# A four-layer graph network on one core: GpSimd waits behind every sixth indirect DMA of a chunk in the second and fourth layer

## The chip, the cores and the metric

The kernel runs on one core of one Trainium2 chip. A core has five engines, each with its own instruction stream: TensorE (PE, matmuls), VectorE (DVE), ScalarE (ACT), GpSimd (POOL) and SyncE (SP). They meet only through semaphores. GpSimd's indirect DMAs, which read or write rows at addresses held in a tile, and the plain DMAs of SP and ACT are carried out by 16 DMA engines. The metric is the time of one execution on the device in microseconds; the time given is the median of several runs.

## The reference, cut to what matters

Four message-passing layers over the same graph of 12,500 nodes with 32 features and 400,000 edges, which are sorted by destination. Each layer makes a message for every edge from the row of its source node, adds the messages up by destination, adds the input and normalises each row.

```python
x = _layernorm(x + _L0_gnn_ref(x, edge_index, edge_weight1, edge_attr_3, edge_attr_5, L0_gnn_W), axis=-1)
x = _layernorm(x + _L1_gnn_ref(x, edge_attr_2, L1_gnn_weight, edge_index), axis=-1)
x = _layernorm(x + _L2_gnn_ref(x, edge_index, edge_attr_2, ...), axis=-1)
x = _layernorm(x + _L3_gnn_ref(x, edge_weight, edge_attr_3, edge_index, ...), axis=-1)
```

The second layer differs in that its message goes from the destination's row to the source node (`edge_index[0]` is the target of the sum):

```python
xj = x[edge_index[1]]
msg = basis[:, 0:1] * (xj @ w2[0])
for k in range(1, k1 * k2):
    msg = msg + basis[:, k:k + 1] * (xj @ w2[k])
out = jax.ops.segment_sum(msg, edge_index[0], num_segments=n_nodes)
```

The fourth layer mixes each gathered row with spherical harmonics and with 384 weights per edge that a small network (one input, 64 hidden values) makes from the edge's distance.

## The kernel before

All edge stages cut the 3,125 edges of each of 128 partitions into 125 chunks of 25 (T = 25), so one indirect DMA moves one row for each of 128 edges and a chunk has 25 of them. A stage is one chunk ahead of its loop, then 31 turns of a loop over four chunks (k = 1 to 4), written out on every engine. The order of the work on each engine is fixed by hand; the engines are tied by semaphores, of which `dv` counts VectorE's instructions.

**Second layer, spread** (about 4,900 to 10,957 us of the span). For each chunk ScalarE (`scalar_chunk1`, L1336) unpacks the rows and the mask, VectorE (`vector_chunk1`, L645) runs a scan (L700), multiplies the rows with the tent basis (L665), and then goes through seven groups of four edges with TensorE and ScalarE: TensorE turns a group (L1668) and raises `p1_t`, ScalarE copies it out of PSUM (L1362) and raises `p1_x`, TensorE multiplies it with the weights (L1677) and raises `p1_y`, VectorE weighs and sums it (L688 and L691, in `mix`, L681). Between the groups VectorE makes one-hot rows (L564), TensorE counts with them (L1651, L1652) and raises `rk`, and VectorE reads the counts (L677 and L679, in `rank`, L673): this gives every edge its place in an order by source node. The last of VectorE's 41 instructions of a chunk writes the 25 columns of addresses (`adr`, L695 reads next; the last cast is L734). GpSimd (`gpsimd_chunk1`, L1893) waits for that and for ScalarE's `p1_lo`, and scatters the 25 x 128 messages of 33 words to DRAM (L1900), 16 increments of semaphore `sc0` to `sc3` each. The message tiles and the address tiles are four deep: VectorE (L681 ff.) and ScalarE (L1340) wait for the scatters of four chunks earlier. Behind the last chunk GpSimd waits for all scatters and joins a barrier of all five engines; then a fold reads the scattered rows.

**Fourth layer** (about 16,119 to 22,527 us). GpSimd (`gpsimd_chunk3`, L1932) waits for the chunk's 25 columns of indices, which SP loads (`sync_rows3`, L2104), and until VectorE has begun the chunk four earlier; then it gathers 25 x 128 rows of 32 words (L1939) into one of four buffers, on `g3_0` to `g3_3`. SP's index load stands behind its waits for ScalarE's progress (`ac_M`, `ac_h`), so a gather runs two to three chunks ahead of its use. VectorE (`vector_chunk3`, L1056) waits for a chunk's rows in `along(0)` (L1103), in the middle of the chunk before. For each of ten groups of two or three edges TensorE makes the 384 weights (L1758) and raises `pe_r`, and VectorE multiplies (L1078/L1081 for two groups that TensorE sums, L1088/L1091 for the others) and reduces (L1100). TensorE also turns vectors along and back (L1745, `tensor_turn3`). The scan of a chunk is L1158. The first chunk's gather is waited for at the start of the layer.

`held` (L163) raises a counter that nobody waits for; it keeps a wait an instruction of its own. The third layer's gathers (L1979) and the first layer's (L1957) are not touched.

Of the kernel before, what the change touches and what calls it, by code (L numbers as in the profile page):

```python
# [17 lines left out]
T = 25  # L18
# [24 lines left out]
def nth4(i, k):  # L43

    return i + 1 + k // 4
# [21 lines left out]
def gnn_kernel(nc, x, src, dst, ea2, ea3, ea5, ew, ew1, W0, W1, G2, MU, SG, ROOT, BIAS, w1, b1, w2, b2, out):  # L67

    ctx = ExitStack()
    with ctx:  # L70
# [10 lines left out]
        def sem(name):  # L81
            if name not in sems:
                sems[name] = ctx.enter_context(nc.semaphore("m_" + name))
            return sems[name]
# [78 lines left out]
        def held(e):  # L163

            e.sem_inc(idle, 1)
# [475 lines left out]
        def v1(c, name):  # L641

            return c * PER1 + (mk["base1"] + ST[name])
# [396 lines left out]
        def v3(c, name):  # L1040

            return c * PER3 + (mk["base3"] + AT3[name])
# [842 lines left out]
        def gpsimd_ends(e):  # L1885
            e.wait_ge(dv.h, mk["bidx"])
            for j in range(NJ):
                if j > 5:
                    e.wait_ge(dv.h, mk["blk", j - 6])
                e.indirect_dma_start(  # L1890
                    blk[j % 6], None, dblk, bass.IndirectOffsetOnAxis(ap=bidx[:, j:j + 1], axis=0)).then_inc(sem(f"bg{j % 6}"), 16)

        def gpsimd_chunk1(e, c, i, k):  # L1893
            s4 = k % 4
            e.wait_ge(dv.h, v1(c, "adr"))
            held(e)
            e.wait_ge(sem("p1_lo"), c + 1)
            held(e)
            for t in range(T):
                e.indirect_dma_start(  # L1900
                    pay_d, bass.IndirectOffsetOnAxis(ap=S1.adr[s4][:, t:t + 1], axis=0), S1.pay[s4][:, 33 * t:33 * t + 33], None).then_inc(sem(f"sc{s4}"), 16)

        def gpsimd_spread(e):
            barrier(e, "gpsimd")
            gpsimd_chunk1(e, 0, None, 0)
            with e.Fori(0, 31) as i:
                for k in range(1, 5):
                    gpsimd_chunk1(e, i * 4 + k, i, k)
            for s in range(4):
                e.wait_ge(sem(f"sc{s}"), (32 if s == 0 else 31) * 400 + 16)  # L1910
            held(e)
# [20 lines left out]
        def gpsimd_chunk3(e, c, i, k):  # L1932
            s = k % 4
            e.wait_ge(sem(f"ix3_{s}"), nth4(i, k) * 16)
            held(e)
            e.wait_ge(dv.h, v3(c - 4, "mA0"))
            held(e)
            for t in range(T):
                e.indirect_dma_start(  # L1939
                    L3.gb[s][:, t], None, T3_d, bass.IndirectOffsetOnAxis(ap=L3.idx[s][:, t:t + 1], axis=0)).then_inc(sem(f"g3_{s}"), 16)  # L1940

        def gpsimd_edges3(e):
            e.wait_ge(sem("st_t3"), 64)
            held(e)
            gpsimd_chunk3(e, 0, 0, 0)
            with e.Fori(0, 31) as i:
                for k in range(1, 5):
                    gpsimd_chunk3(e, i * 4 + k, i, k)
# [318 lines left out]
```

## Time and profile before

| what | value |
|---|---|
| median of 3 runs | 22680.31 us (22676.0 to 22681.32) |
| the profiled execution, its own time | 22688.15 us |
| its span, first to last instruction | 22686.1 us |
| busy in the span: DVE, POOL, PE, ACT | 12322.6, 13239.1, 7417.8, 3280.5 us |
| granted TensorE clock, mean of the span | 0.640 |

The times of rows are in microseconds from the start of the span. A row of the timeline has the start, the duration, the engine, the line of the kernel, the operation and what it writes and reads; in square brackets stands how long the engine had been idle before it, and what ended that: an instruction, a DMA, "issue" (nothing that the profile shows) or "remote" (a semaphore's update that matches no instruction that was ending then). Matmuls are pipelined, and their ends are modelled. Busy time of POOL in an indirect DMA is the making of the DMA; the move itself follows, and its landing shows in the semaphores.

### The profile page before, as it was taken

The numbers are of one execution on the slowest core, as the hardware profiler recorded it, in microseconds if no ns is written. First come the engines' busy times: TensorE is split into PE (matmuls) and PEld (weight loads), VectorE is DVE, ScalarE is ACT, GpSimd is POOL, SyncE is SP. The second block draws the span as 40 slices with busy tenths as digits, with TensorE's granted clock in tenths as the row PEclk, the third lists the DMA queues.
The fourth block names the chain that finished last, engine by engine and source line by source line (L and its number), as shares of the span: only waits on it lengthen the run. The fifth ranks groups of instructions, "written<-read, shape, count | busy, mean of one in ns | idle before, by whom it ended". The sixth has DMA issues, their size and how long they took to land. (4 is left out here: it accounts for less than half of the span.)

```text
span 22686.1 us, 139122 instructions
## 1 busy us (share of the span) xinstructions
PE 7417.8 (33%) x33487; PEld 5530.3 (24%) x33487; DVE 12322.6 (54%) x15713; ACT 3280.5 (14%) x5336; POOL 13239.1 (58%) x13715
## 2 busy tenths in 40 slices
PE   1000000014344343444410000000366666666665
PEld 0000000003233333333310000000255555555553
DVE  5566666646666666666742222222366666666665
ACT  0000000001111111111520000000111111111111
POOL 7766666655555554555667777777544444444444
PEclk6555555556666666666655555555688878888887
DMA  3222222210000000000322222222111111111111
GB/s 93 82 87 85 86 86 86 86 30 18 18 18 18 18 18 18 18 18 18 142 81 53 52 52 52 53 52 52 33 34 34 35 34 34 34 36 35 34 35 29
DMA packets 744244, 1076.69 MB, mean 47 GB/s; under 512 B 375703, under 2 KB 508493, under 8 KB 731294
## 3 DMA queue, kind: packets, MB, share of 16 engines
q0 software_dynamic: 417376, 477.82, 9.1%
q1 hardware_dynamic: 250851, 398.14, 6.2%
q10 hardware_dynamic: 75736, 197.70, 2.4%
q8 instruction: 88, 1.44, 0.0%
q14 instruction: 193, 1.58, 0.0%
HBM read 684.92 MB, written 389.48 MB: 47 GB/s over the span
## 5 line engine op out<-in xcount | busy, mean ns | idle before, releaser
L1939 POOL DMA_INDIRECT s_arena<-d_t,s_arena x3125 | 2957.8, 947 | 3366.9 <-DVE s_arena L1091 1525.9
L1900 POOL DMA_INDIRECT d_pay<-s_arena x3125 | 3034.9, 971 | 2950.8 <-DVE s_arena L697 1531.8
L1979 POOL DMA_INDIRECT s_arena<-d_t,s_arena x3125 | 3328.6, 1065 | 1106.4 <-issue 1024.4
L1957 POOL DMA_INDIRECT s_arena<-d_t,s_arena x3125 | 3001.8, 961 | 1430.2 <-issue 1368.7
L1758 PE MATMUL psall<-s_w2r,s_arena 128*128 128x384 f32 x4750 | 2154.7, 591 | 1709.8 <-DVE s_arena L1091 832.4
L1651 PE MATMUL psall<-s_arena 128*128 128x500 bf16 x1875 | 937.5, 554 | 5086.5 <-remote 2569.3
L992 DVE TENSOR_TENSOR s_arena<-s_arena,psall 128x2400 f32<-128x2400 f32 x125 | 332.0, 2656 | 3147.1 <-DMA s_arena<-d_t,s_arena 3147.1
L1758 PEld LDWEIGHTS psall<-s_w2r,s_arena 128*128 128x128 f32 x4750 | 1454.4, 321 | 2135.4 <-DVE s_arena L1091 895.3
L1677 PE MATMUL psall<-s_arena 128*128 128x128 f32 x6250 | 1319.5, 373 | 1599.5 <-ACT s_arena L1362 1448.2
L1677 PEld LDWEIGHTS psall<-s_arena 128*128 128x128 f32 x6250 | 1136.0, 271 | 1891.8 <-issue 1436.8
L1651 PEld LDWEIGHTS psall<-s_arena 128*128 128x128 bf16 x1875 | 238.2, 127 | 5541.2 <-remote 2609.6
L1088 DVE TENSOR_TENSOR s_arena<-psall,s_arena 128x512 f32<-128x512 f32 x1000 | 787.6, 788 | 1427.2 <-remote 1330.3
L901 DVE TENSOR_REDUCE s_arena<-s_arena 128x600 f32<-128x4200 f32 x125 | 1027.2, 8218 | 801.2 <-remote 682.9
L1840 PE MATMUL psall<-s_tails,s_mfix 128*128 128x32 f32 x6 | 1.9, 412 | 4408.4 <-POOLq L159 4381.9
L1100 DVE TENSOR_REDUCE s_arena<-s_arena 128x64 f32<-128x1024 f32 x1000 | 1398.9, 1409 | 0.2 <-issue 0.2
L677 DVE TENSOR_TENSOR s_arena<-s_arena,psall 128x625 f32<-128x625 bf16 x625 | 503.5, 806 | 1397.7 <-remote 1291.0
L1362 ACT ACTIVATE s_arena<-psall 128x512 f32<-128x512 f32 x875 | 482.6, 552 | 4874.9 <-remote 2494.9
L1668 PE MATMUL psall<-s_ident,s_arena 128*128 128x128 f32 x3125 | 707.8, 364 | 1291.4 <-DVE s_arena L665 1291.4
L1840 PEld LDWEIGHTS psall<-s_tails,s_mfix 128*128 128x128 f32 x6 | 1.5, 311 | 4409.8 <-issue 4382.2
L564 DVE TENSOR_TENSOR s_arena<-s_arena,psall 128x625 bf16<-128x625 f32 x1250 | 962.2, 802 | 135.4 <-issue 135.4
L688 DVE TENSOR_TENSOR s_arena<-psall,s_arena 128x512 f32<-128x512 f32 x875 | 549.6, 628 | 691.8 <-remote 583.5
L1668 PEld LDWEIGHTS psall<-s_ident,s_arena 128*128 128x128 f32 x3125 | 545.7, 194 | 1314.5 <-issue 1314.5
(303 smaller groups left out, 17110.0 us busy)
## 6 DMA issues: line engine op xcount, KB each, us to landing
s_arena<-d_t,s_arena POOLq DMA_INDIRECT x9375
d_scan<-s_arena ACTq DMA_DIRECT2D x375, 400.0 KB
s_arena<-d_ew SPq DMA_DIRECT2D x126, 800.0 KB
s_arena<-d_pay SPq DMA_DIRECT2D x33, 1650.0 KB, 6.8
d_inj<-s_agg SPq DMA_DIRECT2D x125, 400.0 KB
s_arena<-d_inj SPq DMA_DIRECT2D x125, 400.0 KB
d_pay<-s_arena POOLq DMA_INDIRECT x3125
d_fold<-s_arena ACTq DMA_DIRECT2D x33, 1250.0 KB, 4.9
```

What stands on the lines that cost most here:

```text
L564: return e.tensor_tensor(O[sl], h5[:, :, bass.ds(n, 1)].to_broadcast([P, 5, 125]), iob, ALU.is_equal)
L901: e.tensor_reduce(S[:, :, 8:32], w7.rearrange("p m t c -> p t c m"), AX.X, ALU.add)
L1088: e.tensor_tensor(pr[:, :, 0:256].rearrange("p t (b v) -> p t b v", v=16), Rg[:, :, 0:256].rearrange("p t (b v) -> p t b v", v=16), L3.G[s ...
L1100: e.tensor_reduce(L3.sums[s2][:, t0:t0 + n].rearrange("p t c -> p (t c)"), prod(g).rearrange("p t (b v) -> p (t b) v", v=16), AX.X, ALU.ad ...
L1651: e.matmul(R5s[:, 0:4], lhsT, rhs[:, 0:4], start=start, stop=True, skip_group_check=True)
L1668: m = e.transpose(ps[6][:, 128 * t:128 * t + 128], S1.xb[:, 128 * (t0 + t):128 * (t0 + t) + 128], ident[:, :])
L1677: m = e.matmul(ps[2 + yb][:, 128 * t:128 * t + 128], S1.xT[yb][:, 128 * t:128 * t + 128], S1.wt, start=True, stop=True)
L1758: m = e.matmul(ps[BANK[g] + t][:, 0:384], hv_[:, :, t0 + t], L3.w2v if g in ONPE else w2r[:, :], start=True, stop=True)
L1900: e.indirect_dma_start(pay_d, bass.IndirectOffsetOnAxis(ap=S1.adr[s4][:, t:t + 1], axis=0), S1.pay[s4][:, 33 * t:33 * t + 33], None).then_ ...
L1939: e.indirect_dma_start(L3.gb[s][:, t], None, T3_d, bass.IndirectOffsetOnAxis(ap=L3.idx[s][:, t:t + 1], axis=0)).then_inc(sem(f"g3_{s}"), 16)
L1957: e.indirect_dma_start(L0.gb[s][:, t * 128:(t + 1) * 128], None, T0_d, bass.IndirectOffsetOnAxis(ap=L0.idx[s][:, t:t + 1], axis=0)).then_i ...
L1979: e.indirect_dma_start(L2.gb[k][:, t * 96:(t + 1) * 96], None, T2_d, bass.IndirectOffsetOnAxis(ap=L2.idx[k][:, t:t + 1], axis=0)).then_inc ...
```

## The change

A helper `few_out` is added and called behind each of the 25 indirect DMAs of a chunk in the second and in the fourth layer. Behind the 6th, 12th, 18th and 24th it waits until the semaphore of the chunk has all the increments of what was issued on it so far, and then raises the idle counter. Nothing else changes: no DMA, buffer or other wait.

```diff
+        FEW = 6
+
+        def few_out(e, name, before, t):
+
+            if t % FEW == FEW - 1 and t < T - 1:
+                e.wait_ge(sem(name), before + 16 * (t + 1))
+                held(e)
+
         def gpsimd_chunk1(e, c, i, k):
...
             for t in range(T):
                 e.indirect_dma_start(
                     pay_d, bass.IndirectOffsetOnAxis(ap=S1.adr[s4][:, t:t + 1], axis=0), S1.pay[s4][:, 33 * t:33 * t + 33], None).then_inc(sem(f"sc{s4}"), 16)
+                few_out(e, f"sc{s4}", (0 if i is None else i * 400) + (416 if k == 4 else 16), t)
...
             for t in range(T):
                 e.indirect_dma_start(
                     L3.gb[s][:, t], None, T3_d, bass.IndirectOffsetOnAxis(ap=L3.idx[s][:, t:t + 1], axis=0)).then_inc(sem(f"g3_{s}"), 16)
+                few_out(e, f"g3_{s}", (nth4(i, k) - 1) * 400, t)
```

## Rows read from the trace of the kernel before

**Rows 1.** Windows over both layers: length, then busy time of each engine, granted clock, DMA share, GB/s.

```profile
5016.00:10957.00 5941.00, 2401.90 (x11780) 1829.11 (x11780) 3654.63 (x5082) 912.98 (x1609) 3034.90 (x3125) 0.65 0.07 18
16119.00:22426.00 6307.00, 4227.80 (x12966) 3198.77 (x12966) 3869.72 (x4283) 1171.61 (x1713) 2957.85 (x3125) 0.81 0.15 34
```

**Rows 2.** Groups of POOL: busy, mean ns, idle before; then each line's first and last start.

```profile
L1900 POOL DMA_INDIRECT d_pay<-s_arena x3125 | 3034.9, 971 | 2950.8 <-DVE s_arena L697 1531.8 <-issue 915.2 <-DVE s_arena L734 503.8
L1939 POOL DMA_INDIRECT s_arena<-d_t,s_arena x3125 | 2957.8, 947 | 3366.9 <-DVE s_arena L1091 1525.9 <-issue 915.3 <-DMA s_arena<-in_src 536.4
...
L1900 POOL DMA_INDIRECT d_pay<-s_arena x3125: 967/972/987, 5016.3 to 10955.4; - x196
...
L1939 POOL DMA_INDIRECT s_arena<-d_t,s_arena x3125: 942/947/2387, 16119.6 to 22424.2; - x196
```

**Rows 3.** Waits of the second layer, 5,016 to 10,956 us: total, times, longest.

```profile
DVE s_arena L677 <- remote: 1291.0, 226, 12.1
DVE s_arena L688 <- remote: 583.5, 123, 9.5
```

**Rows 4.** Waits of the fourth layer, 16,119 to 22,426 us.

```profile
DVE s_arena L1088 <- remote: 1330.3, 165, 14.3
DVE s_agg L1078 <- remote: 786.8, 101, 14.1
```

**Rows 5.** Timeline of the second layer, one chunk at 8,014 us.

```profile
8023.35 0.81 DVE L677 TENSOR_TENSOR s_arena<-s_arena,psall 128x625 f32<-128x625 bf16 x1 [0.17 <-PE psall L1652]
...
8028.06 0.60 PE L1668 MATMUL psall<-s_ident,s_arena 128*128 128x128 f32 x4
...
8039.83 0.60 ACT L1362 ACTIVATE s_arena<-psall 128x512 f32<-128x512 f32 x1 [13.22 <-remote]
...
8044.61 0.97 POOL L1900 DMA_INDIRECT d_pay<-s_arena  x1 [0.30 <-issue]
8047.65 0.81 DVE L677 TENSOR_TENSOR s_arena<-s_arena,psall 128x625 f32<-128x625 bf16 x1 [11.43 <-remote]
...
8051.77 1.06 PE L1668 MATMUL psall<-s_ident,s_arena 128*128 128x128 f32 x4
...
8052.94 0.60 ACT L1362 ACTIVATE s_arena<-psall 128x512 f32<-128x512 f32 x1 [3.17 <-PE psall L1668]
```

**Rows 6.** Timeline of VectorE: the scans of the second layer's first three chunks.

```profile
4985.34 1.89 DVE L700 TENSOR_TENSOR_SCAN s_arena<-psall,s_arena 128x832 f32<-128x832 f32 x1 [1.88 <-issue]
...
5016.00 1.89 DVE L700 TENSOR_TENSOR_SCAN s_arena<-psall,s_arena 128x832 f32<-128x832 f32 x1
...
5061.58 1.89 DVE L700 TENSOR_TENSOR_SCAN s_arena<-psall,s_arena 128x832 f32<-128x832 f32 x1
```

**Rows 7.** Timeline of the fourth layer, the end of one chunk's gather.

```profile
17024.32 1.51 PE L1745 MATMUL psall<-s_ta,s_ident 128*128 128x312 f32 x4
...
17030.41 0.95 POOL L1939 DMA_INDIRECT s_arena<-d_t,s_arena  x1 [0.31 <-issue]
17035.10 0.69 DVE L1088 TENSOR_TENSOR s_arena<-psall,s_arena 128x512 f32<-128x512 f32 x1 [13.66 <-remote]
```

**Rows 8.** Timeline: the fourth layer's last gather, and two scans behind it.

```profile
22424.18 0.94 POOL L1939 DMA_INDIRECT s_arena<-d_t,s_arena  x1 [0.30 <-issue]
...
22439.09 1.88 DVE L1158 TENSOR_TENSOR_SCAN s_arena<-s_arena 128x832 f32<-128x832 f32 x1
...
22470.63 1.88 DVE L1158 TENSOR_TENSOR_SCAN s_arena<-s_arena 128x832 f32<-128x832 f32 x1
```

**Rows 9.** Timeline: VectorE's last address and the scatter that it releases.

```profile
10923.58 0.18 DVE L734 CAST s_arena<-s_arena 128x25 uint32<-128x25 f32 x1
10924.73 0.97 POOL L1900 DMA_INDIRECT d_pay<-s_arena  x1 [16.55 <-DVE s_arena L734]
```

**Rows 10.** DMA issues of the whole run: count, KB where known, median us from issue to landing.

```profile
s_arena<-in_src SPq DMA_DIRECT2D x375, 12.5 KB, 5.5
...
d_scan<-s_frow,s_fe POOLq DMA_INDIRECT x3, 2.2
```

## The prediction

> **What bounds the kernel now.** I read the windows over the two layers that change, then GpSimd's groups, the list of waits in each layer, and the timeline where those waits end. The second layer takes 5,941 us for 125 chunks, 47.5 us a chunk, the fourth 6,307 us, 50.5 us a chunk; in neither is an engine busy for two thirds of the time [rows 1]. So each is bound by waits. GpSimd makes one indirect DMA every 1.28 us (0.971 busy, 0.30 idle) in the second layer and every 1.25 us in the fourth, hence a burst of 31.9 or 31.3 us a chunk, and then idles 16 to 20 us until VectorE or an index load lets it go on [rows 2]. By this alone its waits would be free.
>
> VectorE's waits say something else. Those that end with "remote" take 1,875 us in the second layer and 2,117 us in the fourth, 15 and 17 us a chunk [rows 3, 4]. The timeline shows where they lie. TensorE's four transposes are over at 8028.66; ScalarE, which needs their semaphore to copy them out of PSUM, starts 11.2 us later, and VectorE's L677 waits 11.4 us, until 8047.65, for counts that TensorE had made by then. The last scatter of the burst was made at 8044.61 to 8045.58. Behind the burst the same pair is quick: the transposes end at 8052.83 and ScalarE starts 0.11 us later. Early in the burst it is quick too: L677 at 8023.35, 9.4 us after the burst's start (8044.61 less 24 x 1.277), waited 0.17 us [rows 5]. The fourth layer shows the same: TensorE's last work ends at 17025.83, the last gather is made at 17030.41, and VectorE gets on at 17035.10 [rows 7]. **My reading:** once about eight or more indirect DMAs of a burst have gone out, TensorE's updates of semaphores reach the others late, until the burst has landed. Two stretches without a burst bear it out. Before the first scatter (5016.3, rows 2) the second layer's chunk takes 30.7 us from scan to scan, the next one, beside a burst, 45.6 us [rows 6]. Behind the last gather (22424.2) a chunk of the fourth layer takes 31.5 us [rows 8].
>
> The Trainium skill, "TensorE: Matmul & The Clock Gate", "The cost: per-tile semaphore tail", says that increments by matmuls serialise and cost 26.3 ns each. By that rule an update would be a matter of tens of ns, 11 us could not be its delay, and the change would only add waits (the third rival, 22,720). The trace agrees behind the burst (0.11 us) and disagrees inside it; I go by the rows.
>
> **The change part by part.**
>
> *The waits.* Four per chunk, 125 chunks, two layers: 1,000 waits. Queued behind each are the next six DMAs of the chunk and then those of the next chunk. What a wait costs GpSimd is not in the trace. Nearest is a lone indirect DMA that lands 2.2 us after its issue [rows 10], and the restart: VectorE's last cast ends at 10923.76, the scatter that it releases starts at 10924.73, 0.97 us [rows 9]. So the next DMA starts 2.2 + 0.97 = 3.2 us behind the sixth instead of 1.28: I take 1.9 us a wait. It cannot be below 0.7 (the sixth must at least be made, 0.97 + 0.97 - 1.28); at the other end stands the index load's 5.5 us to landing [rows 10], 5.2 us a wait. I take 1.9 because a lone indirect DMA is the nearest kind; 1.4 to 2.6 goes into the range. The semaphore's sum in a register and the raise of the idle counter belong to GpSimd's sequencer, which has the sixth DMA's time for them: nothing.
>
> *GpSimd's chunk.* Second layer 31.9 + 4 x 1.9 = 39.5 us, fourth 31.3 + 7.6 = 38.9 us. Today 16 to 20 us of idle time a chunk would cover the 7.6 us; if TensorE's updates come promptly that cover is gone and GpSimd is the bound.
>
> *What gets out of the way.* A group of six is made in 7.7 us, and everything has landed before the seventh starts; the delays begin later than 9.4 us into a burst [rows 5]. So I expect them to vanish, and VectorE's chunk to need 30.7 and 31.5 us [rows 6, 8], less than GpSimd's. VectorE then runs ahead until it waits for buffers four chunks back (second layer) or for rows (fourth): late next is the indirect DMA itself. It would take over 8 us of remaining delay a chunk to change this sum.
>
> *Sum.* Second layer, first scatter to the end: 5,940 us now, 125 x 39.5 = 4,938 then: -1,002. Fourth, first gather to last: 6,306 now, 125 x 38.9 = 4,862 then: -1,443. The tail behind the last gather holds two and a half chunks today and would hold one and a half: about -30. Together -2,475 against the profiled execution's 22,688, that is 20,213; the median of the runs lies 8 us lower, so **20,200 us**. At 1.4 us a wait it is 19,700, at 2.6 us 20,900. The lone burst ends are in this: the barrier behind the second layer and the first gather of the fourth each come 7.6 us later. The index loads of SP stay ahead, since a gather begins two to three chunks before its use. First and third layer, fold and ends are not touched.
>
> **The rivals.**
>
> 1. *Part of the delay stays.* The flush behind a burst took 2 to 4 us from the last DMA's making (8045.58 to 8047.65, 17031.36 to 17035.10 [rows 5, 7]), and a wait gives about 2.2 us between making and making. If a backlog carries over from group to group, each chunk could keep half of its 15 to 17 us and reach 42 to 46 us with GpSimd's own slots: some 250 chunks x 3 to 8 us less than today, 20,900 to 22,000. For it: the flush is of the length of the pause. Against: nothing is late in a burst's first seven DMAs.
>
> 2. *Slower.* The delay hangs on GpSimd being at it, not on how many DMAs are out. Then nothing is released inside a chunk, the burst only gets longer, 39.5 and 38.9 us, and what comes after it today (47.5 - 31.9 = 15.6 us in the second layer, 19.2 in the fourth) still comes after it: 55.1 and 58.1 us a chunk, 250 x 7.6 = 1,900 us more, 24,600. The point from which it decides: a TensorE update made in the second half of a chunk's DMAs still waits until the last of the 25 has landed. For it: the delays do end just behind the burst. Against: in the same burst L677 gets through at 8023.35. The Trainium skill speaks for this side in "DMA: Bandwidth & Descriptors", "Rules for kernel authors": issue a DMA early and wait on its semaphore late, so that its fixed cost overlaps. By that rule the 1,000 waits, each some 2 us there, lay 2,000 us bare, 24,700.
>
> 3. *Nothing either way.* "Remote" has another cause, and GpSimd's 16 to 20 us of idle time hide the waits: only the two ends are left, 2 x 7.6 us and as much for the second gather, about +25, 22,705 to 22,720. The same comes out where a wait costs 4 to 5 us, because GpSimd's chunk then is today's chunk. Against: both stretches without a burst run at 31 us.
>
> **How the numbers follow.** Forecast (19,700 to 20,900): 0.66. Part stays: 0.15. Nothing: 0.07. Slower: 0.12. A measurement of this kernel tells about 0.2%, 45 us, from no change. Faster is 0.66 + 0.15 = 0.81, rounded to 0.82 for the cheaper waits below my bound; same 0.06, as rival 3 may end up just over 45 us; slower 0.12. The range takes the forecast and rival 1: 19,600 to 22,000, which leaves out a little under 2 in 10.
>
> **What would show it.** Right: "remote" leaves VectorE's list of waits in both layers; L1900 and L1939 show the same mean, 0.97 and 0.95 us, with idle time that ends by a landing some 500 times each, 1.9 to 2.2 us over the usual 0.30; the last scatter starts near 9,950 us; VectorE waits for d_pay's scatters or for the gathered rows. Wrong: L677 or L1088 still waits 10 us for "remote" (rival 2), the scans stand 47 us apart with quiet TensorE waits (rival 3), or scans come every 31 us, and GpSimd is not the bound either because waits cost less than I think.

## The result and the profile after

The changed kernel takes 20,608.07 us (median of 8 runs, 20,582.68 to 20,618.05) against 22,674.07 us of the kernel before on the same chip: a ratio of 0.9088, 95% interval 0.9078 to 0.9098. It is 9.1% faster; the forecast of 20,200 us asked for 10.9%. The profiled execution took 20,581.83 us, its span is 20,580.1 us. The helper moves the lines: the scatter is now L1908 and the gather L1948.

The windows over the two layers, with the columns of [rows 1]:

```profile
4994.00:9865.00 4871.00, 2008.18 (x11780) 1531.91 (x11780) 3657.76 (x5084) 910.84 (x1609) 3025.34 (x3125) 0.71 0.09 22
15028.00:20360.00 5332.00, 3931.94 (x13122) 3140.25 (x13122) 3887.45 (x4324) 1180.22 (x1729) 3126.11 (x3125) 0.89 0.18 41
```

The second layer went from 5,941 to 4,871 us, the fourth from 6,307 to 5,332. The work of VectorE and ScalarE is what it was; what left is idle time. TensorE's busy time fell by 394 and 296 us, as its granted clock, a mean over stretches at 1.2 and at 2.4 GHz, rose from 0.65 to 0.71 and from 0.81 to 0.89; since GpSimd turns out to be the bound, this does not set the time. Each line's first and last start, and what ended its idle time (us, times):

```profile
L1908 POOL DMA_INDIRECT d_pay<-s_arena x3125: 963/969/986, 4994.4 to 9864.7; - x196
...
  DMA d_pay<-s_arena: 935.4, 460
...
L1948 POOL DMA_INDIRECT s_arena<-d_t,s_arena x3125: 938/944/2578, 15028.2 to 20359.7; - x196
...
  DMA s_arena<-d_t,s_arena: 1300.5, 464
```

From first to last DMA that is 4,870.3 us, 39.0 a chunk, and 5,331.5 us, 42.7 a chunk. Against [rows 2] this is 1,069 and 973 us less. The second layer's first scatter comes 22 us earlier (not by the change: over all the runs it lies between 4,977 and 5,016 us), and from the last gather to the end of the span it is 220 us instead of 262. Together 2,106 us, which is the whole difference of the two spans.

Each landing was waited for some 460 times as the thing that came last (the other waits are put down to other rows). One such idle stretch is 2.03 us in the second layer and 2.80 in the fourth; 0.30 us of it is there without a wait [rows 2]. The gather's mean is 1,001 ns with a longest of 2,578; its median is 944, where it was 947. The waits of the two layers, which answer to [rows 3, 4]:

```profile
ACT s_arena L1340 <- DMA d_pay<-s_arena: 861.1, 110, 10.0
...
DVE s_arena L700 <- ACT psall L1350: 725.1, 109, 9.6
...
DVE s_arena L677 <- remote: 18.1, 16, 2.6
DVE s_arena L688 <- remote: 17.4, 34, 3.1
...
DVE s_arena L1047 <- DMA s_arena<-d_t,s_arena: 1268.4, 122, 16.4
```

VectorE's "remote" fell from 1,875 to 36 us in the second layer and left the list in the fourth. In its place ScalarE waits for a message tile whose scatter, four chunks back, must have landed (and VectorE's scan for ScalarE), and VectorE waits for the gathered rows. Both are GpSimd's: the first DMA of a chunk starts 1.27 us behind the last of the chunk before, so GpSimd never pauses between chunks any more. It is the bound.

The updates of TensorE are still late, though, only by less. A timeline of the second layer at the end of one group of six (its first scatter was at 7548.22):

```profile
7553.61 0.60 PE L1668 MATMUL psall<-s_ident,s_arena 128*128 128x128 f32 x4
7554.59 0.97 POOL L1908 DMA_INDIRECT d_pay<-s_arena  x1 [0.30 <-issue]
...
7556.95 0.60 ACT L1362 ACTIVATE s_arena<-psall 128x512 f32<-128x512 f32 x1 [5.44 <-remote]
7557.53 0.97 POOL L1908 DMA_INDIRECT d_pay<-s_arena  x1 [1.97 <-DMA d_pay<-s_arena]
```

The transposes are over at 7554.21, some 6 us into the group. ScalarE gets on at 7556.95, 2.7 us later, while GpSimd waits behind its sixth scatter. Six microseconds into a burst was early enough in [rows 5]; behind a pause of only 2 us it is not.

In the fourth layer two things show that the second has not: the long gather, and the wait behind the 24th.

```profile
17585.67 0.94 POOL L1948 DMA_INDIRECT s_arena<-d_t,s_arena  x1 [0.30 <-issue]
17586.64 1.88 DVE L1158 TENSOR_TENSOR_SCAN s_arena<-s_arena 128x832 f32<-128x832 f32 x1
17586.91 2.36 POOL L1948 DMA_INDIRECT s_arena<-d_t,s_arena  x1 [0.30 <-issue]
17589.58 0.94 POOL L1948 DMA_INDIRECT s_arena<-d_t,s_arena  x1 [0.30 <-issue]
...
17616.17 0.02 SPq L2123 DMA_DIRECT2D s_arena<-d_ew  x1
...
17618.21 0.94 POOL L1948 DMA_INDIRECT s_arena<-d_t,s_arena  x1 [0.30 <-issue]
17623.46 0.94 POOL L1948 DMA_INDIRECT s_arena<-d_t,s_arena  x1 [4.30 <-DMA s_arena<-d_t,s_arena]
```

A gather that starts beside VectorE's scan L1158 ends after it, 2.36 us instead of 0.94. And SP issues a load of 912.5 KB (L2122, L2123) 2 us before the 24th gather, and its 12.5 KB of indices (L2118) right behind, 925 KB in all; from the 24th gather it then takes 5.25 us to the next one instead of 3.1. What moved on SP's queue in that stretch, 17,614 to 17,622 us (packets, MB, share of the 16 engines):

```profile
q1 hardware_dynamic: 368, 0.95, 50.0%
```

### The profile page after: what moved, and what is told of

It is laid out like the page before. It is cut to its first block and busy times, and to the rows that moved or that the text cites. A ratio compares the mean times of both kernels' runs of the same rounds, so it can differ in the third digit from the quotient of the medians.

```text
span 20580.1 us, 140618 instructions
## 1 busy us (share of the span) xinstructions
PE 6689.1 (33%) x33487; PEld 5141.4 (25%) x33487; DVE 12305.3 (60%) x15713; ACT 3276.2 (16%) x5336; POOL 13383.7 (65%) x13715
## 3 DMA queue, kind: packets, MB, share of 16 engines
q8 instruction: 88, 1.44, 0.0%
## 5 line engine op out<-in xcount | busy, mean ns | idle before, releaser
L1948 POOL DMA_INDIRECT s_arena<-d_t,s_arena x3125 | 3126.8, 1001 | 2224.9 <-DMA s_arena<-d_t,s_arena 1300.5
L1908 POOL DMA_INDIRECT d_pay<-s_arena x3125 | 3026.0, 968 | 1890.8 <-DMA d_pay<-s_arena 935.4
L1989 POOL DMA_INDIRECT s_arena<-d_t,s_arena x3125 | 3324.1, 1064 | 1110.4 <-issue 1029.0
L1967 POOL DMA_INDIRECT s_arena<-d_t,s_arena x3125 | 2994.1, 958 | 1432.3 <-issue 1396.0
L1651 PE MATMUL psall<-s_arena 128*128 128x500 bf16 x1875 | 845.1, 506 | 4902.2 <-remote 2762.2
L1758 PE MATMUL psall<-s_w2r,s_arena 128*128 128x384 f32 x4750 | 1996.5, 556 | 906.9 <-DVE s_arena L1091 894.2
L901 DVE TENSOR_REDUCE s_arena<-s_arena 128x600 f32<-128x4200 f32 x125 | 1027.2, 8218 | 790.9 <-remote 748.0
L1668 PE MATMUL psall<-s_ident,s_arena 128*128 128x128 f32 x3125 | 621.9, 329 | 2038.1 <-DVE s_arena L665 2023.2
L1677 PE MATMUL psall<-s_arena 128*128 128x128 f32 x6250 | 1095.9, 325 | 242.5 <-ACT s_arena L1362 157.4
L1677 PEld LDWEIGHTS psall<-s_arena 128*128 128x128 f32 x6250 | 937.8, 228 | 476.0 <-issue 203.6
L1047 DVE TENSOR_TENSOR s_arena<-s_arena,psall 128x600 f32<-128x600 f32 x375 | 287.8, 768 | 1283.5 <-DMA s_arena<-d_t,s_arena 1276.8
L1668 PEld LDWEIGHTS psall<-s_ident,s_arena 128*128 128x128 f32 x3125 | 467.5, 172 | 2062.2 <-issue 2062.2
L1514 ACT ACTIVATE s_arena<-s_arena 128x800 f32<-128x800 f32 x125 | 213.9, 1711 | 4042.7 <-issue 2627.9
L1088 DVE TENSOR_TENSOR s_arena<-psall,s_arena 128x512 f32<-128x512 f32 x1000 | 786.4, 786 | 109.6 <-PE psall L1758 72.9
```

What stands on the lines that cost most here:

```text
L901: e.tensor_reduce(S[:, :, 8:32], w7.rearrange("p m t c -> p t c m"), AX.X, ALU.add)
L1088: e.tensor_tensor(pr[:, :, 0:256].rearrange("p t (b v) -> p t b v", v=16), Rg[:, :, 0:256].rearrange("p t (b v) -> p t b v", v=16), L3.G[s ...
L1651: e.matmul(R5s[:, 0:4], lhsT, rhs[:, 0:4], start=start, stop=True, skip_group_check=True)
L1668: m = e.transpose(ps[6][:, 128 * t:128 * t + 128], S1.xb[:, 128 * (t0 + t):128 * (t0 + t) + 128], ident[:, :])
L1677: m = e.matmul(ps[2 + yb][:, 128 * t:128 * t + 128], S1.xT[yb][:, 128 * t:128 * t + 128], S1.wt, start=True, stop=True)
L1758: m = e.matmul(ps[BANK[g] + t][:, 0:384], hv_[:, :, t0 + t], L3.w2v if g in ONPE else w2r[:, :], start=True, stop=True)
```

## The experiments

The kernel before took 22,402 to 22,674 us in the five comparisons; totals in the expectations were reckoned from 22,674, so the ratios decide. A chunk's length below is first to last DMA of the line, divided by 125. A step is the distance between the starts of two DMAs, as the median or mean over the 125 chunks. In the cuts of code `...` marks what is left out, and `h, v`, `at` and `K` stand for what the text says.

**A wait that never waits.** In the second layer on `p1_lo`, in the fourth on the index load's semaphore, both long met (`h` and `v` are the semaphore and its value):

```diff
-                e.wait_ge(sem(name), before + 16 * (t + 1))
+                e.wait_ge(h, v)
                 held(e)
```

> The wait stands at the same places, but for a semaphore that has long been met (p1_lo in the second layer, the index load in the fourth), so GpSimd executes a wait and a raise and does not pause. Theory A (TensorE's updates get out while GpSimd makes no indirect DMA, so a pause is what counts): nothing is released, the chunks keep 47.5 and 50.5 us, total 22,600 to 22,750. Rival C (an executed wait as such lets the updates out): no pause is paid, GpSimd's chunk is 32 to 33 us and VectorE's 31 to 33, total 18,700 to 19,300.

Measured: ratio 1.0043 (1.0027 to 1.0059), chunks of 47.9 and 50.5 us. VectorE's waits:

```profile
DVE s_arena L677 <- remote: 1465.3, 246, 11.4
...
DVE s_arena L1088 <- remote: 1436.2, 177, 15.3
```

The executed wait and the raise leave the steps at 1.28 and 1.25 us and let nothing out; the run is 0.4% longer than before. So it is the pause that counts.

**Two waits a chunk** (`FEW = 12`).

> Waits behind the 12th and 24th DMA only. In the changed kernel GpSimd is the bound (38.95 and 42.65 us a chunk), so two waits less give back 2 x 1.70 us in the second layer and 2 x 1.85 us in the fourth: 35.5 and 39.0 us a chunk, total about 19,700, as long as the updates held inside a group of 12 (up to 14 us, twice a chunk) leave VectorE under that. Rival: updates held in the longer groups put VectorE above GpSimd: chunks of 41 to 45 us and 43 to 47 us, total 20,700 to 21,800, with remote waits of VectorE again.

Measured: 0.9201 (0.9174 to 0.9228), 40.4 and 43.1 us. The rival came true. GpSimd's chunk would have been 35.5 us in the second layer; VectorE's remote waits are back:

```profile
DVE s_arena L1088 <- remote: 518.6, 162, 7.2
...
DVE s_arena L688 <- remote: 429.1, 126, 6.7
...
DVE s_arena L677 <- remote: 334.7, 162, 4.4
```

**The fourth layer's waits moved.** `at` is 5 in the second layer and 1 in the fourth, so that there the waits stand behind the 2nd, 8th, 14th and 20th gather.

```diff
-            if t % FEW == FEW - 1 and t < T - 1:
+            if t % FEW == at and t < T - 1:
```

> Fourth layer: the waits stand behind the 2nd, 8th, 14th and 20th gather instead of the 6th to 24th; second layer as in the change. Theory: the 24th gather's wait takes 4.26 us instead of 1.85 because SP's load of 925 KB runs on the DMA engines just then; behind the 20th, some 5 us earlier, the gather lands before the load starts: 125 x 2.4 = 300 us less, total 20,280 to 20,340. Rival (the last wait of a chunk is dear wherever it stands, or the load moves with it): 20,550 to 20,650.

Measured: 20,301.20 us, 0.8959 (0.8933 to 0.8985). The line of the gather:

```profile
L1948 POOL DMA_INDIRECT s_arena<-d_t,s_arena x3125: 938/944/2591, 15051.0 to 20086.4; - x196
...
  DMA s_arena<-d_t,s_arena: 1056.1, 442
```

That is 5,035 us for the layer, 296 less than in the change, as expected: the 24th wait was dear because of where SP's load stood. The load has not moved away: it still starts some 2 us before the 24th gather, whose step without a wait is 1.25 us. The wait that ends the chunk now costs 1.90 us, and the long gather is still there (2,591 ns).

**The layers apart.** `few_out` in the fourth layer alone:

> The change in the fourth layer alone. Theory: the layers are independent, so the second layer keeps its 5,940 us, the fourth gives 975 us and its tail 42: total 21,640 to 21,680. Rival (the two parts are not additive, for instance by where the DMA queues stand at the fourth layer's start): anything outside that.

Measured, in a single execution: 21,614.03 us against 22,616.17 of the kernel before on that chip, 1,002 less; the fourth layer and its tail gave 1,015 in the change. As far as one execution shows, the two parts add.

**The scan taken away.**

```diff
-                e.tensor_tensor_scan(L3.sof[p2], L3.mrf[p2], L3.sif[p2], 0.0, ALU.mult, ALU.add)...
+                e.tensor_reduce(L3.sof[p2], L3.sif[p2].unsqueeze(2), AX.X, ALU.add)...
```

> The change, with the fourth layer's scan L1158, which reads two SBUF operands, replaced by a reduction over one element that reads one and writes the same 832 values a partition (its sums by destination are left out). Theory: the fifth or sixth gather of a chunk takes 2.37 us instead of 0.94 because the scan keeps GpSimd from making it; without it every gather takes 0.94 to 0.95 us and the chunk is 1.4 us shorter, 125 x 1.4 = 180 us less: 20,400 to 20,450. Rival (the long gather comes from the loop's code or from the start of a chunk): it stays, total 20,560 to 20,620, as VectorE is not the bound.

Measured: 0.9064 (0.9046 to 0.9082). The gather's line:

```profile
L1948 POOL DMA_INDIRECT s_arena<-d_t,s_arena x3125: 938/947/1094, 15027.3 to 20221.1; - x196
```

The longest gather is 1,094 ns where it was 2,578: the scan did it. In the change's trace 120 gathers of the fourth layer took over 1.2 us, and these are the 120 that start inside a scan L1158. Of the 234 scatters of the second layer and the 169 gathers of the first that start inside a scan with one operand in PSUM (L700, L847), none took over 1.13 us. The layer is 138 us shorter, not 180, since the waits grew a little (the 24th step from 5.51 to 5.61 us). The Trainium skill, "GPSIMD Engine Reference", section "Specifications", says that GpSimd's SBUF interfaces are shared with VectorE and contended by VectorE instructions with two SBUF inputs. The trace agrees: 1.42 us more for a gather beside such a scan of 1.88 us. The third layer's gathers, 372 of which took over 1.2 us beside other instructions too, were not looked into.

**Pauses without a wait.** Four runs replace the landing wait by writes of an unused 128 x 128 tile; each write waits for the one before (K is their number):

```diff
-                e.wait_ge(sem(name), before + 16 * (t + 1))
-                held(e)
+                for j in range(K):
+                    e.wait_ge(sem("slack"), ...)
+                    held(e)
+                    e.memset(slack[:, :], 0.0).then_inc(sem("slack"), 1)
```

K = 2 behind every sixth:

> No wait for landing: behind every sixth DMA GpSimd writes a 128x128 scratch tile twice (about 0.2 us each, each behind a semaphore of the one before), so the seventh DMA is made some 0.6 to 0.8 us later than without a pause, when the sixth has hardly landed. Theory A (a pause in making is enough, landing does not matter): GpSimd's chunk about 34.5 us in the second layer and 36 us in the fourth, total 19,100 to 19,700. Rival B (all must have landed, or 0.7 us is too short for the held updates to get out): VectorE waits for remote again, chunks above 40 us, total 21,000 to 22,700.

Measured: 0.9366 (0.9339 to 0.9393), 41.9 and 44.6 us, remote waits again (608 us for the `rank` wait where before had 1,291). That is seven tenths of the change's gain: the rival, but not to its end.

K = 1 behind every second:

> No wait for landing: behind every second DMA one write of a 128x128 scratch tile, which in the short-pause run cost 0.38 us each, so 12 x 0.38 = 4.6 us of pause a chunk in small pieces (the short-pause run had 3.0 us in four pieces, the change has 6.8). Theory D (the updates get out in whatever free time GpSimd leaves, its sum counts): VectorE's chunks a little under those of the short pause (41.9 and 44.7 us): 38 to 40.5 and 40.5 to 43 us, total 20,200 to 20,750. Rival E (a pause lets them out only when it lasts over a microsecond): 0.38 us lets out nothing more, 45 to 48 and 48 to 51 us, total 21,900 to 22,700.

Measured: 1.0028 (1.0018 to 1.0039), 48.4 and 49.6 us. This run does not separate the two: one write lies almost whole in the 0.30 us that GpSimd leaves between DMAs anyway, so the step grew by 0.08 us, not 0.38, and the sum was 1 us a chunk instead of 4.6.

K = 2 behind every third, and K = 3 in groups of eight (the fourth layer behind the 5th, 13th and 21st):

> Behind every third DMA (8 times a chunk) two writes of the scratch tile, which cost 0.76 us in the short-pause run: 6.1 us of pause a chunk in pieces of 0.76, more in sum than the 5.1 us in three pieces that held VectorE under GpSimd at 37.1 us. Theory D (the sum of free time counts): GpSimd is the bound at 31.9 + 0.24 + 6.1 = 38.2 us and 31.3 + 0.23 + 6.1 + about 1 (scan) = 38.6 us, total 19,950 to 20,150. Theory E (a pause lets the updates out only from a length of about a microsecond on, small ones do little): VectorE waits for remote and the chunks stay above 40.5 and 43 us, total 20,800 to 21,400.

> Groups as in the run with every eighth (8, 16, 24 and 5, 13, 21), but the wait for landing is replaced by three writes of the scratch tile: from 0.08 us for one and 0.76 for two, about 1.44 us. Theory F (time counts, not landing; 1.44 us is nearly a wait): VectorE stays under GpSimd, whose chunk is 31.9 + 0.24 + 4.3 = 36.4 us in the second layer and 31.3 + 0.23 + 4.3 + about 0.7 = 36.5 in the fourth, total 19,450 to 19,600. Rival B (landing counts, or the last quarter microsecond does): VectorE's remote waits return, 39 to 41 us and 40 to 43 us, total 20,100 to 20,900.

Measured: 0.8836 (0.8821 to 0.8851) with 38.2 and 38.2 us, and 0.9473 (0.9455 to 0.9490) with 43.3 and 44.7 us. A piece of each, first of every third:

```profile
6999.24 0.97 POOL L1911 DMA_INDIRECT d_pay<-s_arena  x1 [0.30 <-issue]
7000.21 0.22 POOL L1902 MEMSET s_slack<- 128x128 f32 x1
7000.58 0.20 POOL L1902 MEMSET s_slack<- 128x128 f32 x1 [0.15 <-POOL s_slack L1902]
7001.27 0.97 POOL L1911 DMA_INDIRECT d_pay<-s_arena  x1 [0.49 <-issue]
```

then of the groups of eight:

```profile
7008.38 0.97 POOL L1911 DMA_INDIRECT d_pay<-s_arena  x1 [0.30 <-issue]
...
7010.77 0.98 POOL L1911 DMA_INDIRECT d_pay<-s_arena  x1 [0.49 <-issue]
```

The first goes on after 2.03 us, 0.76 more than usual, and VectorE has no remote wait left but 0.5 us in the second layer. The second goes on after 2.39 us, 1.12 us more than usual (I had reckoned 1.44), and the waits are back:

```profile
DVE s_arena L1089 <- remote: 959.2, 177, 18.4
...
DVE s_arena L678 <- remote: 732.4, 269, 5.0
```

So no wait for a landing is needed, and a landing alone does not let all updates out: the 16th increment of a group's last scatter comes 2.16 us behind its start, which in the groups of eight is before the next is begun. Whether it must land at all stays open, since in the groups of three it does so 0.12 us behind the next one's start, while that one is still being made. In both runs GpSimd writes tiles in the pause; what the pauses have in common is that it makes no indirect DMA.

**Three waits a chunk.** `FEW = 8`, in the fourth layer `at = 4`:

> Three waits a chunk: second layer behind the 8th, 16th and 24th DMA; fourth layer behind the 5th, 13th and 21st, so that the first wait lies beside VectorE's scan L1158 and the last one ends before SP's load of 925 KB starts. GpSimd's slots then make 31.9 + 0.24 + 3 x 1.70 = 37.2 us and 31.3 + 0.23 + 3 x 1.85 = 37.1 us a chunk. Theory A with VectorE still under that: total 19,700. Rival (updates held in groups of 8 already put VectorE above GpSimd, part of the way to the 40.5 and 43.2 us that groups of 12 gave): 38.5 to 39.5 and 39.5 to 41.5 us, total 20,050 to 20,450.

Measured: 19,821.73 us, 0.8766 (0.8751 to 0.8780), 37.1 and 38.7 us. GpSimd is the bound in both, with remote waits of 4.3 us a chunk hidden under it in the second layer. The fourth missed its 37.1 us by 1.6: 94 gathers still took over 1.2 us beside the scan, and the steps behind the 5th and 13th took 3.5 and 3.8 us.

**Six small pieces.** K = 2 behind every fourth:

> Two writes of the scratch tile behind every fourth DMA: six pieces of 0.76 us, 4.6 us of pause a chunk; in the run with every third (6.1 us) VectorE had no remote wait left in either layer and GpSimd was the bound. Theory D (the sum of free time counts, and less than 6.1 us will do, as 5.1 us did in three pieces): GpSimd's chunks are 31.9 + 0.24 + 4.6 = 36.7 us and 38.2 - 1.5 = 36.7 us, total 19,560 to 19,700, the fastest of all. Rival (4.6 us is too little: VectorE goes over GpSimd, a third of the way back to the 41.9 and 44.7 us that 3.0 us gave): 38 to 39 and 39 to 40.5 us, total 19,900 to 20,300, with remote waits.

Measured: 19,552.52 us (5 runs), 0.8728 (0.8716 to 0.8740): 12.7% faster than before, and with 4.0% less than the change's ratio the fastest of all. Its DMAs and VectorE's waits:

```profile
L1911 POOL DMA_INDIRECT d_pay<-s_arena x3125: 965/969/1000, 4977.4 to 9559.9; - x196
...
L1952 POOL DMA_INDIRECT s_arena<-d_t,s_arena x3125: 940/944/2602, 14720.0 to 19331.4; - x196
```

```profile
DVE s_arena L689 <- remote: 128.4, 116, 2.8
...
DVE s_arena L678 <- remote: 128.0, 156, 2.3
...
DVE s_arena L1089 <- remote: 14.0, 15, 2.2
```

**The first layer.**

```diff
+                if t == 12:
+                    e.wait_ge(sem(f"g_{s}"), (nth4(0 if i is None else i, k) - 1) * 400 + 16 * (t + 1))
+                    held(e)
```

> The change, and in the first layer one wait more behind the 13th gather of each chunk. There VectorE waits for remote 1,120 us today (L901 and L880, some 9 us a chunk) and a chunk takes 35.2 us against 31.3 us of making. Theory A: the held updates of the first half get out in the middle, VectorE's waits fall by about half, and the chunk goes to the new GpSimd floor of 31.3 + 1.85 = 33.2 us: 125 x 2 = 250 us less than the change, total 20,330 to 20,420. Rival (the first layer's waits have another cause, as TensorE makes few updates there): the wait only costs or is hidden, total 20,600 to 20,850.

Measured: 0.9123 (0.9105 to 0.9141), not faster than the change. The wait lies in idle time: the step behind the 13th grew to 4.0 us, the mean step from a chunk's last DMA to the next one's first fell from 4.85 to 2.55, the chunk stayed at 35.2 to 35.3 us, and L901 and L880 wait 686 and 422 us for remote where they waited 748 and 372. My theory fell there, and the kernel and the trace before say why: both lines stand behind a wait for VectorE's own counter `dv`, and every remote wait of the two, 677 and 360 us between the first and the last gather, ends with an update of it. For L901 the update comes 7.65 us (median) behind the end of VectorE's instruction before. So the first layer's waits are not for TensorE; why `dv` is late there stays open.

All runs side by side (pieces times length, in us a chunk; L2 and L4 are the second and fourth layer):

| run | pause a chunk | chunk L2, L4 | remote waits L2 a chunk | bound |
|---|---|---|---|---|
| before | 0 | 47.5, 50.4 | 15.0 | VectorE |
| one write, every 2nd | 12 x 0.08 = 1.0 | 48.4, 49.6 | 14.9 | VectorE |
| two writes, every 6th | 4 x 0.76 = 3.0 | 41.9, 44.6 | 9.0 | VectorE |
| three writes, every 8th | 3 x 1.12 = 3.4 | 43.3, 44.7 | 9.4 | VectorE |
| wait, every 12th | 2 x 1.70 = 3.4 | 40.4, 43.1 | 6.1 | VectorE |
| two writes, every 4th | 6 x 0.76 = 4.6 | 36.7, 36.9 | 2.1 | GpSimd |
| wait, every 8th | 3 x 1.70 = 5.1 | 37.1, 38.7 | 4.3 | GpSimd |
| two writes, every 3rd | 8 x 0.76 = 6.1 | 38.2, 38.2 | 0 | GpSimd |
| wait, every 6th (the change) | 4 x 1.70 = 6.8 | 39.0, 42.7 | 0.3 | GpSimd |

With up to 3.4 us of pause a chunk VectorE is the bound; from 4.6 us on GpSimd is, and pays every microsecond in full. The remote waits follow the sum only roughly, and neither the number of pieces nor their length alone: in the second layer four pieces of 0.76 us leave 9.0 us and eight leave none, three of 1.12 us leave 9.4 and three of 1.70 leave 4.3. With three writes the fourth layer's chunks are of two kinds, 36 us at the lower quartile and 55 at the upper; that too is left open.

## Why the prediction was right, and where it was not

**The bound.** Right. "Remote" was TensorE's updates held back while GpSimd makes its indirect DMAs: with pauses they leave the list, with a wait that does not pause they stay. The trace before keeps the time of most updates (some records are missing), and it shows this directly. The fourth layer's remote waits (2,117 us) end with updates of `pe_r`, the second's (1,875 us) with updates of `rk` or `p1_y`: all three are TensorE's. In the second layer's bursts one in ten of the 429 recorded updates of `rk` came over 12.5 us behind TensorE's last count, while the 1,504 of VectorE's `dv` and the 275 of ScalarE's `p1_x` all came within 13 ns of an instruction's end. The held ones come out singly: in the chunk of [rows 5] TensorE's ends at 8028.22, 8028.66, 8030.45 and 8030.72 have their updates at 8034.79, 8039.73, 8044.03 and 8047.54. Whether the making holds them or the moves that go with it, the runs do not separate.

**The wait's price.** 1.9 us was taken, 1.4 to 2.6 kept for the range. The second layer's four cost 1.70 us each by the median step (2.97 less 1.27). So the layer gave 1,069 us where 1,002 stood. The first three of the fourth layer cost 1.85.

**The fourth layer's sum: the term that missed.** It said 31.3 + 4 x 1.9 = 38.9 us a chunk and measured 42.7, so 973 us came of 1,443. By mean steps the excess over 31.3 is 1.86, 1.84 and 1.84 for three waits, 4.26 for the one behind the 24th, 1.42 for the long gather, and 0.23 more behind the 13th, which showed in no row of before; together 11.45. The prediction priced all waits alike and took "SP's index loads stay ahead" as all that SP could do; it did not ask which transfers move while GpSimd waits. Once GpSimd is the bound, VectorE and SP run in step with it, so SP's 925 KB meet the same wait in most chunks (the 24th step is over 4.5 us in 102 of 125), and the scan a gather in 120. Moving the waits gave 296 us back, taking the scan away 138. If the two add, which no run with both shows, they account for 434 of the 470 us missing.

**What gets out of the way.** Half right. That VectorE would need less than GpSimd held: GpSimd is the bound in both layers. The reason, that all has landed and that a group of six is shorter than what a burst needs to get late, did not hold. Updates six microseconds into a group are held, and that all has landed is not enough (groups of eight). The 8 us of cover that the prediction named is what made this harmless.

**The rivals.** The first, that part of the delay stays, is what the trace shows, but it did not set the time: the second layer's 39.0 us are under its 42 to 46, and the fourth's 42.7 are GpSimd's own steps. The second, that nothing gets out inside a chunk, fell: the change's waits do let updates out. The waits cost GpSimd 6.9 us a chunk in the second layer, where it had been idle for 16, and the layer got 1,069 us shorter. The Trainium skill, "DMA: Bandwidth & Descriptors", section "Rules for kernel authors", advises to issue a DMA early and to wait on its semaphore late, which would have made these waits a loss; the trace disagrees for this kernel. The third fell with the remote waits.

**The tail and the ends.** About -30 was taken for the tail, -42 came. With the 67 us that the second layer gave beyond its sum and the 22 us of its earlier start, which is luck, that hides 101 of the 470 us missing in the fourth. The last scatter stands at 9,864.7 where "near 9,950" was forecast.

## What to carry to other kernels

An engine that is idle a third of the time can still set the time by what it holds up while it works: where waits end with an update that matches nothing just then ending, look at what the other engines do in the same stretch, and compare one stretch without it. Give such an engine just as much pause as the others need, and check who is the bound at each setting: here 4.6 us a chunk in six small pieces was best, 3.4 too little, 6.8 too much. How to split a given sum is not settled: at 3.4 us two pieces of 1.70 us were better than three of 1.12. Before pricing a wait for a DMA, ask which other transfers will stand in step with it once the waiting engine is the bound.

## What the runs showed of the hardware

- While GpSimd makes indirect DMAs back to back, semaphore updates of TensorE reach the others late, up to 12 us for VectorE's waits in the second layer and 14 in the fourth [rows 3, 4]. They come out when it stops making them, even when it writes a tile instead. Why this is so is not settled by these runs. In the second layer's bursts VectorE's and ScalarE's recorded updates are not late (13 ns at most); in the first layer VectorE's own counter is, 7.65 us behind its instruction where L901 waits for it.
- A pause of 0.76 us eight times a chunk leaves VectorE hardly any wait for them; three of 1.12 us leave 9.4 us a chunk.
- A gather of the fourth layer that starts beside a VectorE scan with two SBUF operands takes 2.4 us instead of 0.94; a scatter of the second that starts beside one with an operand in PSUM takes 0.97 as ever.
- Where GpSimd waits for the landing of a gather of 128 rows, the next one starts 3.1 us behind it, and 5.5 us behind it when a load of 925 KB moves in that stretch.
